# Audio tower on one core: batch 3's moments, rows, turnings and choice of experts one turn later in every engine's order

### What does this kernel compute?

```python
# 1. token stage: windows of 9 rows, additive attention inside each window -> 742 rows
weight = softmax(einsum(tanh(qry + key + b), v)); h = sum(x_win * weight)
# 2. attention over the 742 rows, layernorm before and after
h = h + layernorm(proj(softmax(q @ k.T + rel_bias) * scale @ v))
# 3. mixture of 8 experts, the best 2 of each row, weighted by their probabilities
n = layernorm(h)
probs = softmax(n @ gate_w + gate_b); cw = top2(probs)
for e in range(8):
    out += cw[:, e] * (gelu(n @ W1[e] + b1[e]) @ W2[e] + b2[e])
h = h + out
```

### What was edited?

Only the tables change. Batch 3: on VectorE parts 3 to 9 go from turns x(18), x(20), x(22) to x(22), x(24), x(26), the rows from x(26), x(28) to x(28), x(30), the choice from x(34) to x(42) to x(36) to x(44); the other engines' parts move with them. Batch 2: its choice on VectorE takes three parts at x(14) and x(16) where it took four, and four at x(20) and x(22) where it took two and three.

```diff
-        PE_POST = by_slot((15, 15.5, 16, 22), (22.5, 23) + x(3, 15.5), x(11, 11.5, 15, 27), x(27.5, 31, 31.5, 43.5))
+        PE_POST = by_slot((15, 15.5, 16, 22), (22.5, 23) + x(3, 15.5), x(11, 11.5, 15, 27), x(31, 31.5, 35, 47))
-        ACT_POST = by_slot((15, 16, 18, 22), (22, 23) + x(3, 16), x(11, 12, 17, 26), x(28, 32, 34, 44))
+        ACT_POST = by_slot((15, 16, 18, 22), (22, 23) + x(3, 16), x(11, 12, 17, 26), x(32, 32, 38, 46))
         DVE_POST = in_turns(
...
-                            (22,) * 3 + x(2) * 7 + x(6) * 4 + x(8) * 2 + x(14) * 4 + x(16) * 4 + x(18) * 4 + x(20) * 2
-                            + x(22) * 3 + x(24) * 4,
-                            x(10) + x(12) * 2 + x(18) + x(20) * 2 + x(22) * 4 + x(26) * 4 + x(28) * 2 + x(34) * 5
-                            + x(36) * 4 + x(38) * 4 + x(40) * 4 + x(42) * 4)
+                            (22,) * 3 + x(2) * 7 + x(6) * 4 + x(8) * 2 + x(14) * 3 + x(16) * 3 + x(18) * 4 + x(20) * 4
+                            + x(22) * 4 + x(24) * 3,
+                            x(10) + x(12) * 2 + x(22) + x(24) * 2 + x(26) * 4 + x(28) * 3 + x(30) * 3 + x(36) * 5
+                            + x(38) * 5 + x(40) * 4 + x(42) * 3 + x(44) * 4)
-        POOL_POST = by_slot((9, 12), (15, 20), (22,) + x(2), x(13, 23))
+        POOL_POST = by_slot((9, 12), (15, 20), (22,) + x(2), x(13, 27))
```

### Where does the old version spend its time?

The page is one execution under the profiler, slowest core; times in us unless marked ns, Lnnn a source line. Parts: engine busy times, 40 slices in busy tenths (PEclk is TensorE's granted clock), DMA queues, the critical chain, the costliest instruction groups (busy, mean ns, idle before and its releaser), DMA issues.

```text
span 186.0 us, 3698 instructions
## 1 busy us (share of the span) xinstructions
PE 171.6 (92%) x1252; PEld 97.1 (52%) x1252; DVE 130.1 (70%) x406; ACT 111.7 (60%) x231; POOL 60.7 (33%) x82
## 2 busy tenths in 40 slices
PE   5998899879997999999999898999979899989994
PEld 5654349347874554547455644643624364343443
DVE  4289697768657667565795598189899967963660
ACT  0378659246536779677586857876554546647540
POOL 4000000400700615964308003733673642344320
PEclk9999999999999999999999999999999999999998
DMA  4317139700000000000000000490029187018701
GB/s 111 90 18 159 19 17 214 91 0 4 2 0 4 0 0 4 0 7 0 0 0 4 0 2 4 110 229 1 4 69 239 35 224 156 0 39 231 157 18 23
DMA packets 17299, 10.61 MB, mean 57 GB/s; under 512 B 11650, under 2 KB 16898, under 8 KB 17280
## 3 DMA queue, kind: packets, MB, share of 16 engines
q1 hardware_dynamic: 16672, 10.31, 25.1%
q10 hardware_dynamic: 608, 0.06, 0.2%
HBM read 9.51 MB, written 0.86 MB: 56 GB/s over the span
## 4 chain that ended last, share of the span: by engine, by line
PE 73%; DVE 15%; issue 6%; ACT 4%; POOL 0%; DVEq 0%; POOLq 0%
PE ps L1314 9%; PE ps L1397 9%; PE ps L1286 8%; PE ps L1405 7%; PE ps L1118 5%; PE ps L1300 5%; PE ps L1083 3%; PE ps L1170 3%; PE ps L1348 3%; PE ps L1246 3%; PE ps L1173 2%; PE ps L1229 2%; PE ps L1252 2%; PE ps L1340 2%; PE ps L1324 2%
## 5 line engine op out<-in xcount | busy, mean ns | idle before, releaser
L1067 ACT ACTIVATE ts<-ps,b1s 128x378 f32<-128x378 f32 (+1 forms) x64 | 31.8, 570 | 17.9 <-PE ps L1397 17.9
L690 DVE CUSTOM_DVE_ANT_0 ts<-ps,hankel 126x742 f32<-126x742 f32 x24 | 22.3, 930 | 14.2 <-PE ps L1286 13.4
L1006 ACT ACTIVATE xT<-ts,nmax 126x742 f32<-126x742 f32 x24 | 21.9, 913 | 12.5 <-DVE nmax L690 12.5
L1405 PE MATMUL ps<-ts,w2s 128*64 128x378 f32 (+1 forms) x128 | 24.2, 489 | 1.6 <-DVE kbuf L869 1.3
L400 POOL TENSOR_TENSOR ln<-ln,half_neg 126x6 f32<-126x6 f32 x4 | 5.9, 1479 | 59.0 <-DVE ln L590 59.0
L1397 PE MATMUL ps<-nS,w1s 64*128 64x378 f32 (+1 forms) x128 | 24.5, 497 | 0.0
L1015 ACT ACTIVATE pT<-ps 126x384 f32<-126x384 f32 (+1 forms) x48 | 20.5, 480 | 4.7 <-PE ps L1300 4.3
L1286 PE MATMUL ps<-kS,qk 64*126 64x372 f32 x96 | 22.3, 503 | 0.4 <-DVE qk L651 0.4
L1314 PE MATMUL ps<-pT,vals 126*64 126x378 f32 x96 | 18.6, 496 | 0.5 <-issue 0.3
L1300 PEld LDWEIGHTS ps<-ident,xT 62*126 62x126 f32 (+1 forms) x288 | 12.4, 138 | 10.2 <-issue 8.3
L1300 PE MATMUL ps<-ident,xT 62*126 62x62 f32 (+1 forms) x288 | 15.9, 231 | 1.2 <-ACT pT L1015 1.2
(11 more groups left out here) (174 smaller groups left out, 304.8 us busy)
## 6 DMA issues: line engine op xcount, KB each, us to landing
gb<-gate_rows SPq DMA_DIRECT2D x16, 189.0 KB, 4.2
qk<-gate_rows SPq DMA_DIRECT2D x16, 189.0 KB, 4.0
xT<-in_x_columns SPq DMA_DIRECT2D x2, 375.0 KB, 3.6
hankel<-table_ext SPq DMA_DIRECT2D x1, 675.3 KB
xr<-in_x SPq DMA_DIRECT2D x4, 157.5 KB
w1s<-in_L_ffn_W SPq DMA_DIRECT2D x2, 256.0 KB
out<-h SPq DMA_DIRECT2D x3, 157.5 KB
w2s<-in_L_ffn_W SPq DMA_DIRECT2D x1, 256.0 KB
```

Of the source, the lines that this page charges most:

```text
L690: nc.vector.tensor_tensor_reduce(out=sc[:, i % 2, :].rearrange("p (h m) -> p h m", h=2), in0=s, in1=bias, scale=-1.0, scalar=BIG, op0=ALU. ...
L1006: nc.scalar.activation(pr[:, i % 2, 0:NW], sc[:, i % 2, :], ACT.Exp, bias=nmax[:, i % 2:i % 2 + 1], scale=-1.0, accum_out=rsum[:, i:i + 1] ...
L1067: nc.scalar.activation(ge[:, k % RG, 0:w], ps[:, k % 4, 0:w], ACT.Gelu, bias=b1s[:, k % E:k % E + 1]).then_inc(gelu_done, 1)
L1405: mm(ps[side:side + C, 4 + k // 2 % 2, 0:w], w2s[:, k % E, :], ge[:, k % RG, 0:w], start=True, stop=True).then_inc(down_mm, 1)
```

### How fast was the old version?

| | |
|---|---|
| time, median of 3 runs | 186.75 us |
| the profiled execution's own time | 187.74 us |
| its span in the profile | 186.0 us |
| TensorE busy, mean granted clock | 171.6 us (92%), 0.996 |
| VectorE busy | 130.1 us (70%) |
| ScalarE busy | 111.7 us (60%) |
| GpSimd busy | 60.7 us (33%) |
| the chain that ended last, by engine | TensorE 73%, VectorE 15%, issue 6%, ScalarE 4% |

### Faster or slower?

Slower: a run takes 1.8% more time than it did.

| | before | after |
|---|---|---|
| time, median | 187.03 us (5 runs) | 190.67 us (5 runs, 190.14 to 191.32) |
| ratio | 1 | 1.0178, 95% interval 1.015 to 1.0207 |
| span in the profile | 186.0 us | 188.4 us |
| mean granted clock | 0.996 | 0.987 |
| TensorE busy | 171.6 us (92%) | 172.3 us (91%) |

The change made the kernel 1.8% slower, about 3.3 us by the ratio (the medians lie 3.6 us apart). The forecast was 187.0 us and at most 188.3. Each ratio in this document is taken to runs of the kernel before made together with the kernel in question; their medians lie between 187.03 and 187.72 us, so compare kernels by their ratios.

A forecast was written before the change was run, and what follows sets the result against it. The prediction took TensorE, running its in-order expert products almost without a gap at full clock, as the bound, so only gaps could change. Its terms, -0.9 - 0.3 + 1.3 + 0.2 = +0.3 us on 186.75, gave 187.0 us, range 185.6 to 188.3.

The forecast's parts named there:

- Batch 2's table takes about 0.9 us off a wait of 1.29 us: TensorE's wait for VectorE's sixth gated product: six steps of batch 2's choice ahead of the fifth, not eight; -0.9 us.
- The turning loses its old wait of 0.32 us and gets a new one of about 1.3 us: Batch 3's first turning: old wait goes (-0.3 us), but GpSimd's later power and three copies make a new one (+1.3 us).
- the three copies, priced at 0.3 us each: VectorE copies needed by batch 3's first turning: about 0.3 us each after the power, ending at about 149.2 us.
- The wait at the gate weights grows by 0.2 us: Batch 3's gate weights: more VectorE work before the last step, TensorE later by only four products; 0.63 us wait grows 0.2.
- The store and loads of the gate weights were in time: After batch 3's gate weights: store and loads still land about 1 us before they are needed.
- The opposite way: Batch 3's first turning: power starts earlier as VectorE catches up, new wait only 0.3 us, time 186.0 us; no separate chance.

### Why was the prediction wrong?

The main cause of the slowdown: batch 3's layernorm moments were moved four steps of the experts later on VectorE (two of its turns, where the title's "one turn" holds for the rows and the choice), with GpSimd's power behind them, but the copies (the normalized rows) that need the power moved by two steps only, so VectorE and then TensorE stood still for it. TensorE waited 2.38 us ahead of batch 3's first turning (0.32 us before), and at the end of that gap its granted clock fell from 1.00 to 0.50, at which the turning and the four expert matmuls behind it took 1.5 us longer. With the moments and the power alone put back, the kernel took 186.44 us (ratio 0.996) where the changed one took 190.67 (1.0178): 4.1 us, more than the whole loss of 3.3, since batch 2's half of the change is a gain.

- **Batch 2's table takes about 0.9 us off a wait of 1.29 us: right.** It went to 0.37 us, now ended by ScalarE; four steps later a wait of 0.33 us for VectorE stands where one of 0.23 us for ScalarE had stood. With batch 2's table alone the kernel was 1.2 us faster than before (ratio 0.9937).
- **The turning loses its old wait of 0.32 us and gets a new one of about 1.3 us: the mechanism was right, the size was not.** This is one of the two steps that failed. It measured 2.38 us, 1.1 us more. The mis-sized term is above all the three copies, priced at 0.3 us each: they took 1.50 us, 0.6 us more. The first began at 147.89 us, just after a GpSimd sum of 0.98 us had begun at 147.81, and lasted 0.99 us, until that sum was over, where a free copy takes 0.33. The trace before already had a copy of 1.01 us beside such a sum; the forecast's price came from a row of four copies of which only the first met the end of a sum. The rest is small: set back by the 0.6 us by which the new timeline was ahead before anything had changed, the power ended about 0.25 us later than forecast, TensorE came about 0.2 us earlier, and it started 0.14 us behind the copies. Part of the power's delay is that VectorE's seven moment steps took 1.2 us (144.95 to 146.16), alone in their turn, where before they had taken 0.9 us with steps of batch 2's choice between them. The page "SBUF — State Buffer" of the Trainium skill, section "SBUF: two separate sides", says that VectorE in some modes and GpSimd take a shared port pair by an exclusive lock, and that the loser stands blocked for the whole instruction; this copy, ending with GpSimd's sum, agrees, as does the one in the trace before, though no run here took the sum away.
- **What the prediction left out: the clock.** This is the other step that failed, and the larger term: it treated a wait as costing its own length, and the 1.5 us that followed stood in its sum at nothing. The granted clock was 1.00 to 147 us and 0.50, the lower level of 1.2 GHz, from before 149.5 to after 151.5 us; TensorE had been idle from 147.15 to 149.54 us. The turning took 0.86 us and not 0.51, the four matmuls behind it 2.59 us and not 1.44. With three useless matmuls (2.17 us) put into the gap the clock stayed at 1.00 and the time fell to 189.31 us (1.0086), 1.7 us less, though the rows came no sooner. The page "TensorE: Matmul & The Clock Gate" of the Trainium skill, section "What's actually happening", says that a gate sets the clock by how busy TensorE has been recently, to 1.2 GHz when idle; both runs agree.
- **The wait at the gate weights grows by 0.2 us: right in kind, short in size.** It grew from 0.63 to 1.15 us. Of VectorE's way there, the last step but one took 0.76 us where it had taken 0.21: it ran beside a GpSimd sum (165.66 to 166.64 us), which before had ended 0.1 us ahead of it. With the choice of experts alone late, step and wait were the same, 0.76 and 1.15 us; that the sum is what lengthened the step is not shown by a run without it. With only the choice of experts late, the kernel was about 0.9 us slower than with batch 2's table alone. The store and loads of the gate weights were in time, as forecast: behind this point VectorE waits for TensorE only, as before.
- **The opposite way, a power that starts early because VectorE catches up, did not happen.** Its start went from 144.18 to 146.25 us.

In sum the forecast had -0.9 - 0.3 + 1.3 + 0.2 = +0.3 us. In its place stand, from the rows: -0.9 for the first wait, +2.1 for the second (2.38 - 0.32), +1.5 for the clock and +0.5 for the gate weights, +3.2 us.

Moving only the place of the turning on TensorE does not mend it. With the turning behind the four matmuls the wait was 2.14 us, now for the gated product that stands behind the copies in VectorE's order, and the kernel took 193.0 us.

### What carries over to other kernels?

Where each engine has a fixed order, move a producer and its consumer together: the work that stands between a value's last input and its first use is the slack of every engine that it passes through. Here one gated product of 0.6 us was left between the moments and the copies on VectorE, and GpSimd's power with its small product takes 1.6 us. Price a new wait of TensorE at its length plus what a lower clock would add to the work behind it, and count a step's price from a row in which the neighbouring engine was as busy as it will be. When a wait appears, look for the engine that is itself waiting: putting the waiter elsewhere only hands the wait on.

### What did the runs show of the hardware?

- One wait of TensorE of 2.38 us, in otherwise dense work, brought the granted clock down to 0.50, and it stayed there behind the wait until after 151.5 us although work had begun again at 149.54 us. With the first turning moved behind the four matmuls, where the wait was 2.14 us, it fell as well and was still 0.50 from 155 to 157 us. A wait of 1.29 us in the kernel before did not lower it.
- A float32 matmul of 378 columns with a 128-row, 128-column stationary operand took 0.68 us (six in 4.08 us), one with 64 rows or 64 columns 0.37 to 0.39 us (four in 1.49 to 1.54 us). Each leaves two records of about 0.48 us in the trace, whichever kind it is; the starts tell them apart.
- A VectorE copy of 126 x 128 elements took 0.33 us free and 0.99 us when a GpSimd sum had started just before it; a copy of 0.98 to 1.01 us stands beside a sum in all eight traces. A product of two 126 x 48 operands took 0.21 us free and 0.76 us beside a sum.
